# The first layer computed for sequences sorted by condition, in a phase of its own ahead of the eight groups

**Trace summary.** How to read it: one execution, slowest core, us unless ns; L and a number is a source line. 1 busy time by engine, 2 the same in 40 slices (tenths; PEclk the granted TensorE clock), 3 DMA queues, 4 the chain that set the end, 5 groups by cost and what they waited for, 6 DMA issues and landing times.

```text
span 1588.5 us, 30090 instructions
## 1 busy us (share of the span) xinstructions
PE 1350.4 (85%) x9536; PEld 1065.7 (67%) x9537; DVE 895.6 (56%) x2128; ACT 485.3 (31%) x990; POOL 621.0 (39%) x603
## 2 busy tenths in 40 slices
PE   6648997997997997998997955735999999999994
PEld 4336565665665664665665644525999999999994
DVE  6254667676576676586586584275444444444441
ACT  2203414423323322332332311241333333333331
POOL 3025336435536446445454441242222222223221
PEclk9759997998898998998998975857999999999997
DMA  9001102102102111111111101506777777777775
GB/s 248 23 0 27 41 1 47 61 5 50 54 10 43 53 26 27 53 26 26 53 26 26 40 0 60 192 14 203 194 195 196 193 197 196 197 196 199 195 200 147
DMA packets 140148, 148.56 MB, mean 94 GB/s; under 512 B 78794, under 2 KB 118984, under 8 KB 140040
## 3 DMA queue, kind: packets, MB, share of 16 engines
q1 hardware_dynamic: 124024, 124.70, 25.9%
q0 software_dynamic: 13584, 17.78, 6.8%
q10 hardware_dynamic: 2496, 5.51, 1.0%
HBM read 124.95 MB, written 27.21 MB: 96 GB/s over the span
## 4 chain that ended last, share of the span: by engine, by line
PE 71%; DVE 14%; issue 5%; ACT 4%; POOL 2%; DMA 1%; SPq 1%; POOLq 0%; DVEq 0%; ACTq 0%
PE banks_b L916 13%; PE banks_a L903 8%; PE banks_b L903 8%; PE banks_b L529 8%; PE banks_a L529 7%; PE banks_b L747 7%; PE banks_a L591 3%; PE banks_a L603 2%; PE banks_a L667 2%; PE banks_b L687 2%; PE banks_b L763 2%; PE banks_a L554 1%; DVE ssum L1263 1%; PE banks_b L716 1%; DVE late L1321 1%
## 5 line engine op out<-in xcount | busy, mean ns | idle before, releaser
L916 PE MATMUL banks_b<-w2high,hid_h 128*128 x568 | 166.5, 293 | 0.0
L916 PE MATMUL banks_b<-w2high,hid_l 128*128 x568 | 160.5, 283 | 0.0
L916 PE MATMUL banks_b<-w2low,hid_h 128*128 x568 | 160.4, 282 | 0.0
L1598 DVE COPY xsT<-banks_a 128x256 f32<-128x256 f32 x71 | 30.1, 425 | 214.8 <-PE banks_a L891 214.8
L951 ACT ACTIVATE hid<-banks_a,b1c 128x128 f32<-128x128 f32 x288 | 82.1, 368 | 191.4 <-PE banks_a L903 191.4
L903 PE MATMUL banks_a<-xsT,w1slot 128*128 128x128 f32 x1152 | 136.4, 277 | 3.4 <-DMA w1slot<-L_cond_exp_w 3.4
L903 PEld LDWEIGHTS banks_a<-xsT,w1slot 128*128 128x128 f32 x1152 | 133.7, 194 | 3.8 <-issue 3.8
L1792 POOL DMA_INDIRECT sums<-ys,idxc x71 | 110.7, 1560 | 56.2 <-POOL idxc L1789 51.5
L903 PE MATMUL banks_b<-xsT,w1slot 128*128 128x128 f32 x1120 | 130.8, 275 | 0.0
L903 PEld LDWEIGHTS banks_b<-xsT,w1slot 128*128 128x128 f32 x1120 | 128.2, 192 | 0.0
L951 ACT ACTIVATE early<-banks_a,colv 128x512 f32<-128x512 f32 (+1 forms) x104 | 69.3, 701 | 191.0 <-PE banks_a L591 88.6
(11 more groups left out here) (283 smaller groups left out, 2947.7 us busy)
## 6 DMA issues: line engine op xcount, KB each, us to landing
w1slot<-L_cond_exp_w SPq DMA_DIRECT2D x71, 1024.0 KB
early<-fside_Bx16xSxS SPq DMA_DIRECT2D x64, 256.0 KB, 3.9
xs<-rows_in SPq DMA_DIRECT2D x71, 129.0 KB, 4.7
w2raw<-L_cond_exp_w SPq DMA_DIRECT2D x8, 1024.0 KB, 12.6
early<-x SPq DMA_DIRECT2D x8, 512.0 KB, 4.4
sums<-xres SPq DMA_DIRECT2D x8, 512.0 KB, 3.9
sums<-ys,idxc POOLq DMA_INDIRECT x71, 3.8
rows_in<-sc SPq DMA_DIRECT2D x8, 129.0 KB, 2.7
```

Source lines behind the costliest of these rows:

```text
L916: last = mm(bank8(6 + k)[:, 0:D], h[:, k, f, :], w[:, bass.ds(e * FC + f, 1), :].rearrange("p a n -> p (a n)"), start=(f + n == 0), stop=( ...
```

**Old kernel.**

| | before |
|---|---|
| device time, median of 3 runs | 1590.46 us (1585.05 to 1592.47) |
| the span of the profiled execution | 1588.5 us (its own time outside the profile is not recorded) |
| PE busy in the span | 1350.4 us (85%) |
| DVE busy | 895.6 us (56%) |
| ACT busy | 485.3 us (31%) |
| POOL busy | 621.0 us (39%) |
| mean granted TensorE clock, of full speed | 0.897 |
| length of one round, from context product (line 716) to context product: 493.19 to 609.78 | 116.6 us |
| experts, share of the span by window 1100 to 1588 | 488 us |

**Computes.**

```python
out_nr = gelu(x @ w1_nr + b1_nr) @ w2_nr + b2_nr            # 256 -> 256 -> 256
out_tsr = gelu(x @ w1_tsr + b1_tsr) @ w2_tsr + b2_tsr       # 256 -> 256 -> 256
h = gelu(x @ w1_sr + b1_sr)                                 # 256 -> 512
h = gelu(h @ w2_sr + b2_sr)                                 # 512 -> 256
out_sr = h @ w3_sr + b3_sr                                  # 256 -> 256
out = where(c == 0, out_nr, where(c == 1, out_tsr, out_sr)) # c: the condition of the sequence
x1 = layernorm(x + out) * gamma + beta
```

**Change tried.** The first layer leaves stream A. Small products of one-hot matrices sort the 64 sequences by condition into 18 tiles of 4 places (256 tokens), so that all sequences of a tile have one condition; places that stay empty read the last sequence and are stored past the result. All 18 tiles go through one form of the layer: four chunks of first products (for conditions 0 and 1 two of them belong to the neighbouring branch), then either second products whose result is used or a third stage for condition 2, with zero matrices where a condition has none, and column factors that switch the terms. The second and third products are done in float32r in three parts (high times high, high times low, low times high) instead of float32. Results are written to a tensor `x1n` in device memory; stream A then loads its groups from there and starts at the transposes `A.x1`. Ten of the 18 tile rounds are unrolled and carry the setup work of the other layers. Statistics semaphores are merged. The order of the remaining steps of the list is kept. The steps and functions of the first layer shown above (`a_xT` to `a_r0`, `a_mask0` and so on) are deleted; the diff leaves these lines out, with the setup and the sorting.

```diff
-A_UNITS = ([(f"xT{c}", "dve", (c,)) for c in range(2)]
-           + [(n, "act", (k % 4,)) for k, n in enumerate(["nr0", "nr1", "ts0", "ts1", "sr0", "sr1", "sr2", "sr3"])]
-           + [("su0", "act", (0,)), ("su1", "act", (1,)), ("y0", "dve", (2,)), ("y1", "dve", (3,)),
-              ("r00", "dve", (0,)), ("r01", "dve", (1,)), ("x10", "act", (2,)), ("x11", "act", (3,)),
+A_UNITS = ([("x10", "act", (2,)), ("x11", "act", (3,)),
               ("dn", "act", (0,)), ("ex", "dve", (1,)), ("u0", "dve", (2,)), ("u1", "dve", (3,)),
...
-ORDER = ["A.xT", "C.h4", "B.s0", "A.hid0", "B.e0", "C.tok", "A.hid1a", "B.m0", "C.hf", "A.mask0",
-         "A.hid1b", "A.sr2a", "B.t0", "B.bias", "B.p0", "C.lg", "B.s1", "A.sr2b", "B.e1", "C.ge", "C.hr",
-         "A.mask1", "B.m1", "C.rk", "A.out", "B.t1", "A.r0", "B.p1", "B.o", "C.ct", "A.x1", "B.r2",
-         "A.dn", "C.b2", "A.ex", "B.h3", "C.scat", "A.up", "B.f1a", "A.r1", "B.f1b", "B.f1c", "B.f1d",
-         "B.f2a", "A.x2", "B.f2b", "A.q", "B.r3", "A.k", "A.v0", "A.v1", "A.bias"]
+ORDER = ["C.h4", "B.s0", "B.e0", "C.tok", "B.m0", "C.hf", "B.t0", "B.bias", "B.p0", "C.lg", "B.s1", "B.e1",
+         "C.ge", "C.hr", "B.m1", "C.rk", "B.t1", "B.p1", "B.o", "C.ct", "A.x1", "B.r2", "A.dn", "C.b2", "A.ex",
+         "B.h3", "C.scat", "A.up", "B.f1a", "A.r1", "B.f1b", "B.f1c", "B.f1d", "B.f2a", "A.x2", "B.f2b", "A.q",
+         "B.r3", "A.k", "A.v0", "A.v1", "A.bias"]
+
+SQ = 4
+RT = SQ * S
+NR = B // SQ + 2
+NSLOT = NR * SQ
+RN = RT // P
 
...
+            def load_x(t_, k):
+                for s in range(SQ):
+                    q = sp.value_load(seqs[0:1, 0, part(t_, SQ, s, 1)], min_val=0, max_val=B - 1)
+                    sp.dma_start(rx_in[(s % 2) * S:(s % 2 + 1) * S, k, s // 2, :],
+                                 t["x"][bass.ds(q, 1), :, :].rearrange("a s d -> (a s) d"))\
+                        .then_inc(sem(f"rx_loaded{k}"), 16)
+
+            def refill_x(t_, k):
+                sp.wait_ge(sem("rxT_filled"), t_ + 1)
+                sp.wait_ge(sem("rx_based"), t_ + 1)
+                load_x(t_ + 2, k)
+
+            def store_n(t_, k):
+                sp.wait_ge(sem("rn_ready"), t_ + 1)
+                for s in range(SQ):
+                    q = sp.value_load(seqs[0:1, 1, part(t_, SQ, s, 1)], min_val=0, max_val=B + NSLOT - 1)
+                    sp.dma_start(x1n[bass.ds(q * S, S), :], rn[(s % 2) * S:(s % 2 + 1) * S, k, s // 2, :])\
+                        .then_inc(sem(f"rn_stored{k}"), 16)
+
...
+            for t_ in range(2):
+                refill_x(t_, t_ % 2)
+            with sp.Fori(1, NR // 2 - 1) as j:
+                for k in range(2):
+                    store_n(2 * j + (k - 2), k)
+                    refill_x(2 * j + k, k)
+            for t_ in range(NR - 4, NR):
+                store_n(t_, t_ % 2)
             for duo in range(2):
                 load_bias(0, duo)
+            for k in range(2):
+                sp.wait_ge(sem(f"rn_stored{k}"), 16 * SQ * (NR // 2))
+            sp.dma_start(xin, x1n_v[:, 0:TT, :]).then_inc(sem("x_loaded"), 16)
 
             sums_v = sums[0:B * S, :].rearrange("(n p) d -> p n d", p=P)
 
...
             def load_group(i):
-                sp.wait_ge(*ua.read(i - 1, "y1"))
-                sp.dma_start(xin, x_v[:, part(i, TT), :]).then_inc(sem("x_loaded"), 16)
+                sp.wait_ge(*ua.filled(i - 1, "x11"))
+                sp.dma_start(xin, x1n_v[:, part(i, TT), :]).then_inc(sem("x_loaded"), 16)
...
+            def r_xT(t_, k):
+                pe.wait_ge(sem(f"rx_loaded{k}"), 8 * SQ * (t_ - k) + 16 * SQ)
+                if not first(t_):
+                    pe.wait_ge(sem("rx_split"), t_)
+                for c in range(DC):
+                    for n in range(RN):
+                        last = nc.tensor.transpose(PX[:, c * RT + n * P:c * RT + (n + 1) * P], rx_in[:, k, n, ck(c)],
+                                                   ident[:, :])
+                last.then_inc(sem("rxT_filled"), 1)
+
+            def r_up(t_, k):
+                pe.wait_ge(sem("rx_split"), t_ + 1)
+                pe.wait_ge(sem("rw_high"), t_ + 1)
+                pe.wait_ge(sem("rw_low"), t_ + 1)
+                for f in range(4):
+                    if f % 2 == 0 and not first(t_):
+                        pe.wait_ge(sem("rh_ready"), 2 * t_ + (f // 2 - 1))
+                    for n, (w, x) in enumerate(((w1now[0], rx_h), (w1now[0], rx_l), (w1now[1], rx_h))):
+                        for kk in range(2):
+                            last = mm(PH[f // 2][:, (f % 2) * RT:(f % 2 + 1) * RT], w[:, kk, f, :], x[:, kk, :],
+                                      start=(n + kk == 0), stop=(n == 2 and kk == 1))
+                    if f % 2:
+                        last.then_inc(sem("rh_filled"), 1)
+
+            def r_turn(t_, k):
+                pe.wait_ge(sem("ru_copied"), 2 * t_ + 2)
+                if not first(t_):
+                    pe.wait_ge(sem("rg_ready"), t_)
+                for c in range(DC):
+                    for n in range(RN):
+                        last = nc.tensor.transpose(PG[:, c * RT + n * P:c * RT + (n + 1) * P], ru[:, n, ck(c)], ident[:, :])
+                last.then_inc(sem("rg_filled"), 1)
+
+            def r_mid(t_, k):
+                at = (cls(t_, 0), cls(t_, 1))
+                if first(t_):
+                    pe.wait_ge(sem("w_split"), 4)
+                for p in range(2):
+                    pe.wait_ge(sem("rh_split"), 2 * t_ + (p + 1))
+                    for n in range(RN):
+                        if p == 0 and not first(t_):
+                            pe.wait_ge(sem("ru_copied"), 2 * t_ + (n - 1))
+                        for kk in range(2):
+                            w = [a[:, bass.ds(at[p] + kk, 1), :].rearrange("p a n -> p (a n)") for a in (w2hi, w2lo)]
+                            for m, (h, b) in enumerate(((rh_h, w[0]), (rh_h, w[1]), (rh_l, w[0]))):
+                                last = mm(PU[n][:, 0:D], h[:, 2 * p + kk, n * P:(n + 1) * P], b,
+                                          start=(p + kk + m == 0), stop=(p == 1 and kk == 1 and m == 2))
+                        if p:
+                            last.then_inc(sem("ru_filled"), 1)
+
+            def r_down(t_, k):
+                w3 = cls(t_, 2)
+                pe.wait_ge(sem("rg_split"), t_ + 1)
+                if not first(t_):
+                    pe.wait_ge(sem("ry_ready"), t_)
+                for n in range(RN):
+                    for kk in range(2):
+                        w = [a[:, bass.ds(w3 + kk, 1), :].rearrange("p a n -> p (a n)") for a in (w2hi, w2lo)]
+                        for m, (g_, b) in enumerate(((rg_h, w[0]), (rg_h, w[1]), (rg_l, w[0]))):
+                            last = mm(PZ[:, n * D:(n + 1) * D], g_[:, kk, n * P:(n + 1) * P], b,
+                                      start=(kk + m == 0), stop=(kk == 1 and m == 2))
+                last.then_inc(sem("rz_filled"), 1)
+
+            def r_round(t_, k):
+                r_up(t_, k)
+                if not last_tile(t_):
+                    r_xT(t_ + 1, 1 - k)
+                if not first(t_):
+                    r_turn(t_ - 1, 1 - k)
+                r_mid(t_, k)
+                if not first(t_):
+                    r_down(t_ - 1, 1 - k)
+
+            setup_slots()
+            setup_cols()
+            r_xT(0, 0)
+            pe.wait_ge(sem("w_split"), 3)
+            for t_ in range(UNROLLED):
+                r_round(t_, t_ % 2)
+                if t_ in setup:
+                    setup[t_]()
+            with pe.Fori(UNROLLED // 2, NR // 2 - 1) as j:
+                for k in range(2):
+                    r_round(2 * j + k, k)
+            for t_ in range(NR - 2, NR):
+                r_round(t_, t_ % 2)
+            r_turn(NR - 1, 1)
+            r_down(NR - 1, 1)
+
...
+            def r_w(t_, k):
+                e = act.value_load(tcls[0:1, 0, part(t_, 1)], min_val=0, max_val=4)
+                acts(w1now[0], w1cat[0][:, :, bass.ds(e, 4), :].bitcast(F32), ACT.Copy).then_inc(sem("rw_high"), 1)
+
+            def r_up(t_, k):
+                act.wait_ge(sem("b1t_ready"), t_ + 1)
+                for p in range(2):
+                    act.wait_ge(sem("rh_filled"), 2 * t_ + (p + 1))
+                    if not first(t_):
+                        act.wait_ge(sem("rh_split"), 2 * t_ + (p - 1))
+                    for f in (2 * p, 2 * p + 1):
+                        last = acts(rh_f[:, f, :], PH[p][:, (f % 2) * RT:(f % 2 + 1) * RT], ACT.Gelu, bias=b1t[:, k, f:f + 1])
+                    last.then_inc(sem("rh_ready"), 1)
+
+            def r_turn(t_, k):
+                act.wait_ge(sem("rg_filled"), t_ + 1)
+                if not first(t_):
+                    act.wait_ge(sem("rg_split"), t_)
+                for c in range(DC):
+                    last = acts(rg_f[:, c, :], PG[:, c * RT:(c + 1) * RT], ACT.Gelu, bias=col("L0_cond_b2_sr", c))
+                last.then_inc(sem("rg_ready"), 1)
+
```

(202 more changed lines are left out.)

473 lines of the change are left out of this document (238 added, 235 removed), and 2 rows, old and new, of the table VECS.

**Outcome.** Change in run time: +16.6%.

The changed kernel takes 1852.99 us (median of 4 runs, 1850.02 to 1855.71) against 1589.26 us of the kernel before (the three runs of the table above and one more): 1.1662 times the time before, 95% interval 1.163 to 1.1694. It is slower, as forecast, but by 264 us where about 82 were forecast; the time lies far above the stated range of 1610 to 1735 us.

The account below looks back on a forecast made before the run. The prediction held TensorE (107 of 120 us) not the only limit: the softmax chain sets waits that layer-zero products fill. 1590 us plus 144 before the first full round minus 50 gave about 1680, with setup overlap 1672; 80% range 1610 to 1735.

Parts of the forecast that it names:

- an overlap: Setup work: some overlap of it takes the summed forecast from about 1680 us to 1672 us.
- Direction: Whole kernel: slower by over 0.5%, chance 0.85; faster by over 0.5%, 0.11; within 0.5%, 0.04.
- Seven rounds give back 50 us: Rounds with all three streams: each falls from 116.6 us to about 109, so seven give back 50 us.
- The two softmax halves: Softmax in each round: 2 to 3 us less per half, mainly as gelus, table loads and masks no longer precede the exponent.
- 1 us for the transposes of x: Each full round: 1 us saved on the transposes of x.
- 1 us for the way back to rows: Each full round: 1 us saved on the way back to rows.
- 2 us on VectorE: Each full round: 2 us saved on VectorE.
- The term for the clock: Each full round: some 3 us lost because TensorE after longer idling starts at a lower clock.
- The softmax chain sets the wait: Scores to transposes, second half: 19.1 us; TensorE's about 17 us of layer-zero products only fill waits for the softmax chain.
- A tile takes 10.5 us: New serial phase: 7.8 us of TensorE work at full clock, 10.5 us a tile in order, 189 for 18 tiles.
- 12 us to store and reload: Between the tile phase and group zero: storing the results and reloading them takes 12 us.
- 45 us for the rest of group zero: Before the first full round: the rest of group zero takes about 45 us in place of 61.6 us.

**Why the prediction was right in its direction and wrong in its size.**

The main cause of the measured 264 us: layer zero's work (the first layer's) in the rounds cost next to nothing, because TensorE did it while VectorE, GpSimd and ScalarE worked on the softmax, and the change moved it to a phase of its own where every microsecond is on the path. With 56 of layer zero's 68 products per group left out of the kernel before, about 184 us of TensorE's work (an estimate), the kernel gained only 19.5 us (0.9885 times the time, 0.9865 to 0.9905), all before the first scores of round 1. The new phase starts its first product at 24.0 us and ends its last at about 326 us: 302 us for 18 tiles, 16.8 us each, with little given back later (10.9 us from the first scores to the end).

The forecast of 1672 us was 181 us short: 131 us of that lie ahead of the first scores, 113 of them in the tiles; 39 us are what the rounds did not give back; 12 us had been taken off for an overlap that did not show.

Where the rounds' time went is read from TensorE's timelines, as averages over rounds 2 to 7 in us. "Filled" is the changed kernel with useless products in the softmax waits, "thinned" the kernel before with 56 of layer zero's 68 products left out:

| stretch of a round | before | changed | filled | thinned |
|---|---|---|---|---|
| first scores to transposes | 16.8 | 14.6 | 14.6 | 15.8 |
| to the first context product | 8.8 | 9.8 | 9.7 | 10.1 |
| to the second scores | 5.8 | 5.8 | 5.7 | 5.8 |
| to transposes | 18.8 | 16.6 | 17.0 | 17.3 |
| to the second context product | 3.4 | 4.7 | 3.3 | 5.4 |
| to the next round's scores | 62.6 | 64.0 | 61.9 | 62.8 |
| whole | 116.1 | 115.4 | 112.4 | 117.1 |

Point by point:

- Direction, and the reason for it: right. The forecast held that a phase was bought for rounds that can't shrink by the work taken out. TensorE's 107 us of 120 in the rounds looked like the limit, but they were not: a round took 115.8 us before and 115.4 after. Products of no use added in the softmax waits of the changed kernel, some 122 us of work, made it 19.7 us faster.
- "Seven rounds give back 50 us": wrong, 10.9 us came back, 6.8 of them in round 1. The forecast's own terms make 5 to 7 us a round, 35 to 49 in seven, not the 7.6 that lead to 109. The two softmax halves gave what was estimated, 2.2 us each. The step that failed is the small terms: 1 us for the transposes of x, 1 us for the way back to rows and 2 us on VectorE. In the changed kernel these stretches even grew, by 1.4 us before the next scores and by 1.0 and 1.3 us before the context products. They do not come back with most of the clock restored either (0.86 over these rounds, 0.76 changed, 0.92 before): with the waits filled, the long stretch before the next scores took 0.7 us less than in the kernel before, and the stretches from transposes to context products together 0.8 us more. The term for the clock was right: with the waits filled a round took 112.4 us in place of 115.4, so idling cost at least 3.0 us a round, where some 3 had been put in. In the changed kernel the transposes after the second wait took 3.81 us instead of 1.91.
- "The softmax chain sets the wait": right in the main. In the kernel before, TensorE's own products also held the transposes up a little: thinned, these two stretches got 1.0 and 1.5 us shorter, while those behind them got 1.3 and 2.0 us longer at the lower clock.
- "A tile takes 10.5 us": the step that failed most, 302 us instead of 189 for the phase. The estimate looked only at the four engines and took the transfers of x as free. In SyncE's program the four loads of tile t+2 stood behind the four stores of tile t-2, which wait for the norm, which ScalarE does after a gelu whose input TensorE transposes only after the last load has landed. Each tile went round this ring in 17.35 us on average, some 9.1 of them issuing eight transfers. With the loads put ahead of the stores, and nothing else changed, a tile near the end took 10.3 us, the phase 217 us and the kernel 1772.3 us (1.1151 times the time before, 1.1094 to 1.1208): this order cost 80.7 us. So the estimate of the engines' chain was right for tiles alone, and what it left out was SyncE's order. Some 28 us above the estimate stay, and fewer issues do not remove them: with single transfers as well the phase took 219.5 us. By the traces they lie for the most part in a second wait for x near the start, 7.8 us, where the loads of the third tile stand behind the setup's transfers in SyncE's program, and in four steps of 12 to 16 us around the tiles that carry setup. What these cost was not tested.
- "12 us to store and reload": it took 25.4 us. SyncE issues eight bias transfers (9.7 us) between the last store and the reload of group zero. That was read from the trace; moving the reload ahead of them was not tried.
- "45 us for the rest of group zero": 55.4 us from its first transposes to the first scores. The same stretch of the kernel before took 63.5 us, so it shrank by 8 us, not 17. Of the 8, 7 can be seen in the trace before: TensorE waited 5.07 us for the end of a setup calculation on VectorE and then transposed x of the next group (1.97 us); both now lie in the phase.

The sum by what was measured: 24.0 + 302 + 25.4 + 55.4 = 406.8 us to the first scores against 132.15, less 10.9 us afterwards: 263.8 us. Of it 80.7 us are the order of loads and stores. With SyncE's share removed as far as tried (one transfer in place of four each way, and the load first: 1763.75 us, one run) about 170 us are left, which are the serial phase and the way to its results and back.

The Trainium skill, page "Perfetto Trace Analysis", section "Identifying the Most-Contended Engine", advises to optimize the most contended engine first, the one with the highest occupancy; for TensorE it calls the matmul busy share a poor measure and would judge by the share of peak arithmetic and by the busy share of the weight loads. The reservation matters here: by busy time TensorE came first (107 us of 120), and work taken from it did not shorten a round; its weight loads were busy 71.9 us, less than VectorE's 82.7. No run here takes work from VectorE, so whether that measure points to the right engine is not shown. Its section "Optimization Strategy" says that regimes with different limits may gain from being interleaved; the change undid such an interleaving, and the runs agree with the page.

The Trainium skill, page "TensorE: Matmul & The Clock Gate", section "What's actually happening", says that "the default state is throttled, and activity releases the throttle". The trace agrees: transposes after 9.53 us of idling took 3.81 us where they took 1.91, and the kernel with products added in the waits was granted more clock (0.86 against 0.76 over rounds 2 to 7) and ended earlier.

**What to carry to other kernels.**

Before work is taken out of an interleaved loop, look at which engine ends each stretch of it: work that a busy-looking engine does while it would wait for others can be worth next to nothing when removed, and costs its full time where it is put alone. In a software pipeline the engine that issues transfers is a stage like the others: write down its program, with its time per issue, and never let a load that can go early stand behind a store that must come late. And a test that costs little, adding useless products in the wait or leaving most of the suspected ones out, tells whether an engine's share of busy time is a bound. Do both if the clock depends on the load: thinning alone lowers it and can hide a gain.

**What the runs showed of the hardware that was not expected.**

- Issuing is not small beside moving. Four transfers of 64 KB with addresses read from memory occupied SyncE for 4.47 to 4.65 us, 1.1 to 1.2 us each, while they land 2.1 us (median) after issue; eight transfers of 256 KB of the bias took 9.7 us to issue, so it is not the address alone; one transfer of 256 KB in consecutive rows took 0.38 us, so it is not the size either. What sets it is not shown. The Trainium skill, page "DMA: Bandwidth & Descriptors", section "Issuing engines are not separate DMA queues", calls the time that an issuing sequencer spends "usually small relative to the DMA itself". Here it was more than half of the transfer's time and 9.1 of the ring's 17.35 us, where it counted in full: 4.2 us less of issuing a tile made the tile phase 58 us shorter over 14 tiles. The measurement decides.
- More work on TensorE shortened the kernel: 140 float32 products of 512 columns in otherwise idle waits made it 19.7 us faster. The gain lies in the transposes and the stretch behind the second wait, whose work did not change (64.0 to 61.9 us on average for that stretch, and in one round a granted clock of 1.00 against 0.92); the products in the first wait, which ended 4.45 us before it did, gained nothing.
- Less work did not shorten a round and even left it slightly longer: with layer zero's products thinned out, 116.9 us against 115.8, at a granted clock of 0.78 against 0.93.
